# Two expert blocks at a time, and two scatter-adds under way, in a small mixture-of-experts layer

## The diff under test

TensorE's steps take two blocks j and j + 1: both wide halves of the first layers of blocks j + 2 and j + 3, both narrow halves, the transposes of blocks j + 4 and j + 5, then the second layers of j and j + 1. `HT` has four buffers; the two new ones lie where `SQ` and `X2` were. VectorE stages and takes tokens two blocks at a time and four ahead. Before the loop the first layers of blocks 0 and 1 and the transposes of blocks 2 and 3 are written out.

Scatter-adds have one semaphore for even and one for odd blocks, and GpSimd no longer waits for the one before. VectorE does, between bias and weight: block j waits for scatter-add j - 1 if its expert is another than that of block j - 1, and else for scatter-add j - 3. The value to wait for is made on the chip (`scatter_after`) and read into a register for each block from 3 on. Before the bias is added, VectorE waits as before for the scatter-add that last read the same `Y` buffer, j - 2. Even and odd blocks have spare rows of their own, so a second set is zeroed. Gathers are asked for eight blocks ahead of the scatter-add and not four, with four buffers as before.

```diff
-        HT = [carve(arena3, at3, HID).rearrange("p (k t) -> p k t", k=HC) for _ in range(2)]
+        HT = [v.rearrange("p (k t) -> p k t", k=HC) for v in (*(carve(arena3, at3, HID) for _ in range(2)),
+                                                              SQ[:, :, :].rearrange("p c d -> p (c d)"),
+                                                              X2[:, :, :].rearrange("p c d -> p (c d)"))]
...
+        def over_pairs(eng, step):
+
+            for j in range(0, XRING, 2):
                 step(j, j)
+            with eng.Fori(1, LOOP_END // XRING) as turn_no:
+                for r in range(0, XRING, 2):
+                    step(XRING * turn_no + r, r)
+            for j in range(LOOP_END, NBLK, 2):
                 step(j, j % XRING)
...
                             sp.wait_ge(zeros_set, 1)
-                            sp.dma_start(out[DUMP:DUMP + P, :], zeros[:, :]).then_inc(dump_in, 16)
+                            for i in range(2):
+                                sp.dma_start(out[DUMP + i * P:DUMP + (i + 1) * P, :], zeros[:, :]).then_inc(dump_in, 16)
...
-                pool.wait_ge(dump_in, 16)
+                pool.wait_ge(dump_in, 32)
+                for j in range(XRING, AHEAD):
+                    gather(j)
                 for j in range(NBLK):
-                    if j + XRING < NBLK:
-                        gather(j + XRING)
+                    if j + AHEAD < NBLK:
+                        gather(j + AHEAD)
                     pool.wait_ge(y_weighted, j + 1)
-                    if j >= 1:
-                        pool.wait_ge(scattered, 16 * j)
                     pool.indirect_dma_start(out, bass.IndirectOffsetOnAxis(ap=slot_dest[:, j:j + 1], axis=0), Y[j % 2], None,
-                                            compute_op=ALU.add).then_inc(scattered, 16)
+                                            compute_op=ALU.add).then_inc(scattered[j % 2], 16)
...
-                    wait_past(act, y_filled, j - 1)
+                        wait_past(act, y_filled, j - XRING + 1)
...
-                link(dve.tensor_scalar(slot_dump, tok, 0.0, dump_1[:, 0:1], ALU.is_equal, ALU.mult))
+                for i in range(2):
+                    odd = slice(i, NBLK, 2)
+                    last = dve.tensor_scalar(slot_dump[:, odd], tok[:, odd], 0.0, dump_1[:, i:i + 1], ALU.is_equal, ALU.mult)
+                link(last)
...
+                link(dve.tensor_tensor(changes, blk_expert_f[:, 1:NBLK], blk_expert_f[:, 0:NBLK - 1], ALU.not_equal))
+                dve.scalar_tensor_tensor(scatter_after[:, 1:NBLK], changes, 16.0,
+                                         landed_two[:, :, :].rearrange("o a b -> o (a b)")[:, 0:NBLK - 1], ALU.mult, ALU.add)
...
+                def weigh_output(j0, j, i):
                     e = dve.value_load(blk_expert[0:1, bass.ds(j, 1)], min_val=0, max_val=E - 1)
                     dve.wait_ge(y_filled, j + 1)
-                    wait_past(dve, scattered, 16 * (j - 1))
+                    wait_past(dve, scattered[i], 8 * j0)
                     dve.tensor_tensor(Y[i], y_ps[i], b2_b[:, bass.ds(e, 1), :].rearrange("p o d -> p (o d)"), ALU.add).then_inc(y_biased, 1)
                     dve.wait_ge(y_biased, j + 1)
+                    if not isinstance(j, int) or j >= 3:
+                        landed = dve.value_load(scatter_after[0:1, bass.ds(j, 1)], min_val=16, max_val=16 * NBLK)
+                        dve.wait_ge(scattered[1 - i], landed)
+                    elif j >= 1:
+                        dve.wait_ge(scattered[1 - i], 16 * ((j + 1) // 2))
                     dve.tensor_scalar(Y[i], Y[i], slot_weight[:, bass.ds(j, 1)], None, ALU.mult).then_inc(y_weighted, 1)
+
+                def step(j0, r0):
+                    later = pair(j0 + 4)
+                    for i, j in enumerate(later):
+                        stage(j, i)
+                    for i, j in enumerate(later):
+                        take_tokens(j, i)
+                    if isinstance(j0, int) and j0 == 0:
+                        gather_weights()
+                    for i, j in enumerate(pair(j0)):
+                        weigh_output(j0, j, i)
...
                 stage(1, 1)
                 split_weights()
                 take_tokens(1, 1)
-                for h in range(2):
-                    weigh_slots(h)
+                stage(2, 0)
+                weigh_slots(0)
+                stage(3, 1)
+                take_tokens(2, 0)
+                take_tokens(3, 1)
+                weigh_slots(1)
...
+                def step(j0, r0):
+                    later = pair(j0 + 2)
+                    for i, j in enumerate(later):
+                        first_wide(j, i)
+                    for i, j in enumerate(later):
+                        first_narrow(j, i)
+                    if isinstance(j0, int) and j0 == 0:
                         list_weights()
+                    for h, j in enumerate(pair(j0 + 4)):
+                        turn(j, r0 + h)
+                    for h, j in enumerate(pair(j0)):
+                        second_layer(j, h, r0 + h)
 
                 pe.wait_ge(lists_ready, 1)
                 turn(0, 0)
-                first_layer(0, 0)
+                first_wide(0, 0)
+                first_narrow(0, 0)
                 turn(1, 1)
+                first_wide(1, 1)
+                first_narrow(1, 1)
+                turn(2, 2)
+                turn(3, 3)
                 pe.wait_ge(w2_in, 16 * E)
-                over_blocks(pe, step)
+                over_pairs(pe, step)
```

More of the change, by code:

```diff
@@ L55 @@
 XRING = 4
+AHEAD = 8
+LOOP_END = 32
 W1W = HID + HID // 2
@@ L247, in build @@
         tile_no = sb("tile_no", [P, TILES], BF16)
-        dump_1 = sb("dump_1", [P, 1])
+        dump_1 = sb("dump_1", [P, 2])
+        landed_two = sb("landed_two", [1, (NBLK + 1) // 2, 2])
+        scatter_after = sb("scatter_after", [1, NBLK], I32)
         rt = {nm: sb(f"rt_{nm}", [P, TILES, E]) for nm in ("a", "b", "rest")}
@@ L278, in build @@
         blk_expert_f = carve(x_flat, x_at, NBLK)[0:1, :]
+        changes = carve(x_flat, x_at, NBLK - 1)[0:1, :]
         blk_expert = sb("blk_expert", [1, NBLK], I32)
@@ L338, in build @@
         hid_filled, hid_done, y_filled = sem("hid_filled"), sem("hid_done"), sem("y_filled")
-        y_biased, y_weighted, scattered = sem("y_biased"), sem("y_weighted"), sem("scattered")
+        y_biased, y_weighted = sem("y_biased"), sem("y_weighted")
+        scattered = [sem(f"scattered{i}") for i in range(2)]
         def wait_filled(e, k):
@@ L375, in wait_past, with pair @@
                 e.wait_ge(s_, v)
-        def over_blocks(eng, step):
-            tail = 3
-            for j in range(XRING):
+        def over_pairs(eng, step):
+            for j in range(0, XRING, 2):
                 step(j, j)
[L382 to L385, removed]
+            with eng.Fori(1, LOOP_END // XRING) as turn_no:
+                for r in range(0, XRING, 2):
+                    step(XRING * turn_no + r, r)
+            for j in range(LOOP_END, NBLK, 2):
                 step(j, j % XRING)
+        def pair(j):
+            return [j + h for h in range(2) if not isinstance(j, int) or j + h < NBLK]
         with nc.Block() as block:
@@ L624, in _ @@
                 act.activation(tag[:, :, 0, :], oh_blk, ACT.Copy, scale=row_base[:, 0:1]).then_inc(tags_ready, 1)
[L626 to L629, removed]
-                    wait_past(act, y_filled, j - 1)
[L631 to L634, removed]
+                def step(j0, r0):
+                    for h, j in enumerate(pair(j0)):
+                        e = act.value_load(blk_expert[0:1, bass.ds(j, 1)], min_val=0, max_val=E - 1)
+                        act.wait_ge(hid_filled, j + 1)
+                        wait_past(act, y_filled, j - XRING + 1)
+                        for hc in range(HC):
+                            last = act.activation(HT[r0 + h][:, hc, :], hid_ps[h][hc], ACT.Gelu,
+                                                  bias=b1_sb[:, bass.ds(e, 1), hc:hc + 1].rearrange("p o h -> p (o h)"))
+                        last.then_inc(hid_done, 1)
                 act.wait_ge(b1_in, 16)
                 act.wait_ge(lists_ready, 1)
-                over_blocks(act, step)
+                over_pairs(act, step)
             @block.vector
@@ L1106, in first_layer, with first_narrow @@
                                   start=hc % HB == 0, stop=False, skip_group_check=True)
+                def first_narrow(j, i):
                     for m in range(HB):
@@ L1120, in second_layer @@
                     for hc in range(HC):
-                        last = pe.matmul(y_ps[i], HT[i][:, hc, :], w2_sb[:, bass.ds(e, 1), hc, :].rearrange("p o d -> p (o d)"),
+                        last = pe.matmul(y_ps[i], HT[r][:, hc, :], w2_sb[:, bass.ds(e, 1), hc, :].rearrange("p o d -> p (o d)"),
                                          start=hc == 0, stop=hc == HC - 1)
```

20 lines of the change are left out of this document (7 added, 13 removed).

## The program it belongs to

```python
logits = xf @ gate_w.T
probs = softmax(logits)
top_w, top_i = top_k(probs, 2)
top_w = top_w / (sum(top_w) + 1e-9)
for each expert e and each of its tokens t:
    hidden = gelu(xf[t] @ w1[e] + b1[e])         # 192 -> 768
    final[t] += top_w * (hidden @ w2[e] + b2[e])  # 768 -> 192
h = h + final
```

## The kernel as it stood

| | |
|---|---|
| median of 3 runs | 648.37 us (639.27, 648.37, 650.65) |
| the profiled execution, its own time | 639.4 us |
| its span, first to last instruction | 637.6 us |
| mean granted TensorE clock | 0.943 of full speed |
| TensorE busy | 538.5 us (84%) |
| VectorE busy | 430.0 us (67%) |
| ScalarE busy | 341.5 us (54%) |
| GpSimd busy | 231.6 us (36%) |

### Its profile

One profiled execution on the slowest core, in us unless ns is written; L12 is line 12 of the kernel. 1 busy time (PEld: TensorE's weight loads), 2 busy tenths in 40 slices (PEclk: granted clock), 3 DMA queues, 4 the chain that ended last, 5 costly groups with the idle time before them and its releaser, 6 DMA issues.

```text
span 637.6 us, 11853 instructions
## 1 busy us (share of the span) xinstructions
PE 538.5 (84%) x3480; PEld 322.5 (51%) x3481; DVE 430.0 (67%) x859; ACT 341.5 (54%) x795; POOL 231.6 (36%) x281
## 2 busy tenths in 40 slices
PE   0658799988999899999998878426999999999990
PEld 0323323433344233533353332415999999999990
DVE  3489987888798999897678987376643434343420
ACT  1132676677788888788977856210333333334340
POOL 6860430417052150103113110003356666656541
PEclk9977999999999999999998999755999999999996
DMA  4182052135534180312333369822133232333321
GB/s 117 45 116 37 25 86 36 30 72 87 64 52 91 22 129 10 65 45 52 50 71 83 54 158 255 265 89 92 18 58 50 51 49 51 48 52 47 54 33 13
DMA packets 40562, 45.00 MB, mean 71 GB/s; under 512 B 10404, under 2 KB 34854, under 8 KB 40519
## 3 DMA queue, kind: packets, MB, share of 16 engines
q0 software_dynamic: 12864, 19.97, 18.5%
q1 hardware_dynamic: 27654, 24.52, 17.6%
HBM read 17.88 MB, written 7.60 MB: 40 GB/s over the span
## 4 chain that ended last, share of the span: by engine, by line
PE 63%; DVE 18%; issue 8%; DMA 6%; ACT 3%; POOL 0%; SPq 0%; POOLq 0%; DVEq 0%; ACTq 0%
PE psum L1121 11%; PE psum L973 10%; PE psum L1105 7%; DVE MX L745 5%; PE psum L1034 5%; PE psum L1010 5%; PE psum L1110 5%; PE psum L1041 4%; PE psum L1026 4%; DVE arena L759 4%; DMA result<-T,slot_dest 4%; PE psum L1063 3%; PE psum L998 2%; PE psum L1052 1%; ACT arena L596 1%
## 5 line engine op out<-in xcount | busy, mean ns | idle before, releaser
L596 ACT ACTIVATE arena<-psum 128x512 f32<-128x512 f32 x384 | 206.9, 615 | 42.5 <-PE psum L1034 27.5
L632 ACT ACTIVATE arena<-psum,b_sb 128x128 f32<-128x128 f32 x234 | 64.6, 375 | 127.2 <-PE psum L1110 127.2
L745 DVE TENSOR_REDUCE MX<-psum 128x1 f32<-128x512 f32 x192 | 123.4, 681 | 8.1 <-PE psum L1026 7.9
L759 DVE SCALAR_TENSOR_TENSOR arena<-arena 128x1024 f32<-128x1024 f32 x96 | 120.4, 1266 | 11.9 <-ACT arena L596 11.5
L973 PE MATMUL psum<-arena 128*17 128x512 f32 x768 | 102.0, 604 | 5.7 <-DVE arena L759 5.7
L511 POOL DMA_INDIRECT result<-T,slot_dest x39 | 68.6, 1759 | 73.8 <-DMA result<-T,slot_dest 50.9
L1121 PE MATMUL psum<-arena 128*128 x468 | 86.3, 335 | 0.0
L369 POOL DMA_DIRECT2D KS<-arena x72 | 36.8, 512 | 118.1 <-PE psum L1041 58.9
L1121 PEld LDWEIGHTS psum<-arena 128*128 128x128 f32 x468 | 75.0, 190 | 4.7
L1026 PE MATMUL psum<-late_stacks,arena 96*128 96x512 bf16 x144 | 57.5, 409 | 12.2 <-DMA late_stacks<-arena 7.3
L1041 PE MATMUL psum<-KS,QS 96*128 96x512 bf16 x192 | 66.4, 386 | 1.0 <-issue 0.5
(11 more groups left out here) (175 smaller groups left out, 643.0 us busy)
## 6 DMA issues: line engine op xcount, KB each, us to landing
late_stacks<-arena POOLq DMA_DIRECT2D x72, 64.0 KB, 4.3
QS<-arena SPq DMA_DIRECT2D x72, 64.0 KB, 3.6
KS<-arena POOLq DMA_DIRECT2D x72, 64.0 KB, 3.6
arena<-w SPq DMA_DIRECT2D x8, 576.0 KB, 8.1
arena<-arena SPq DMA_DIRECT2D x54, 64.0 KB, 4.4
arena<-w SPq DMA_DIRECT2D x8, 384.0 KB, 6.0
x_rows<-X SPq DMA_DIRECT2D x4, 384.0 KB, 2.5
result<-H SPq DMA_DIRECT2D x4, 384.0 KB, 3.1
```

Of the source, the lines that this page charges most:

```text
L596: act.activation((P1, P2)[ps][:, n % PRING, :], s, ACT.Exp, scale=(QSCALE, SIM_SCALE)[ps]).then_inc(done, 1)
L745: dve.tensor_reduce(MX[:, g % 2, CT * i + c:CT * i + c + 1], slot(k), AX_X, ALU.max).then_inc(freed[k % RING], 1)
L759: dve.scalar_tensor_tensor(p, p, 1.0, p, ALU.is_ge, ALU.mult).then_inc(masked, 1)
```

## A guess before measuring

TensorE, 4.58 us per block, was taken as the bound. Pairing saves 7.4 us, the start costs 2.1, leaving 5.3, of which 4.6 reach the end: 648.4 - 4.6 = 643.8 us on the median; range 633 to 652.

## Measured

Change in run time: -0.95%.

The changed kernel takes 640.39 us (median of 20 runs, 632.94 to 643.27), the kernel before 646.99 us in as many runs (639.27 to 650.65). The ratio is 0.9905 with a 95% interval of 0.9877 to 0.9934: some 6.1 us faster, about 1%, which counts as the same by the measure of 2%. The ratio leaves out runs more than 1.5% above the fastest of their kernel, so it isn't quite the quotient of the two medians. The forecast was 4.6 us and 643.8.

The account below looks back on a forecast made before the run.

Parts of the forecast that it names:

- The pairs: TensorE's loop: narrow mode entered 21 times, not 39, removing 18 x 0.41 = 7.4 us; a pair takes 8.75 us.
- the rival that they aren't: TensorE's loop: the mode change is not what costs, 4.58 us per block stay; 651.2 us on the median; chance 0.08.
- The start: Before block 2's first layer: TensorE newly waits about 2 us for VectorE's staging and tokens; counted as 2.1 us lost.
- the rival that had the largest chance behind the forecast: TensorE's clock falls to 1.2 GHz in the new wait at the start, costing 1.7 us; 645.5 us; chance 0.22.
- The waits at changes: VectorE's waits for landings where the expert changes: some 2.6 us longer at 7, 13, 27; cost to TensorE taken at 0.
- the cover: At 7, 13, 27 VectorE's next tokens end 3.9 us after the narrow halves; TensorE comes for them after 0.44 + 4.0.
- the rival that these waits reach TensorE: Three expert changes inside a pair delay TensorE, 7.8 us at most; 651.6 us on the median; chance 0.10.
- Late landings: Two scatter-adds under way land later; pairs wait above 5.0 us; at 6.0 us 662.7, 2.2% slower; chance 0.08.
- TensorE's sum: TensorE's last second layer ends 7.4 - 2.1 = 5.3 us earlier.
- The tail: Chain of scatter-adds 35, 36, 38 at the end: the last starts at 622.8, not 627.44; 4.6 of TensorE's 5.3 us arrive.
- Scatter-add 35 starts 0.8 later: Tail step: block 35 weighed at 611.2, its scatter-add starts 0.8 us later at 612.0 and lands at 615.5.
- a second bound just under the first: Row of scatter-adds, each 3.5 us to landing and about 0.8 to the next: a cycle of 4.3 us or more.

Follow-up runs that it names:

- e1: Changed kernel with wide, narrow, wide, narrow halves in a pair, the narrow ones no longer grouped; experts' part 191.1 us against 185.4, ratio to the kernel before 1.0008.
- e5: Changed kernel with block 2's tokens and stage 3 ahead of most weight products on VectorE before the loop; experts' part 183.9 us against 185.4.
- e9: Changed kernel with GpSimd's strict scatter-add order again, but waiting for the landing first and the weighed block second; experts' part 189.0 us.
- e3: Changed kernel with every block set as an expert change, so each VectorE weighing waits for the scatter-add before; experts' part 194.6 us, 650.94 us in all.
- e2: Changed kernel with GpSimd again letting each scatter-add wait until the one before has landed; experts' part 191.8 us, ratio to the kernel before 1.0024.
- e6: Changed kernel with empty blocks counted to the last expert, so block 36 is no change; experts' part 184.0 us against 185.4.
- e10: Kernel before the change with GpSimd's two waits swapped, landing first, weighed block second; experts' part 190.6 us against 191.4.

## Afterwards

### Why the prediction came out as it did

The range held, and the mechanism was right; the gain was forecast at 4.6 us and is 6.0 in the traces. Of the 3.4 us from 643.8 to 640.39 these are 1.4, and 1.4 are the level: the kernel before has a median of 646.99 in 20 runs and not 648.37. The other 0.6 lies within the spread of the runs.

**The pairs: right.** The forecast was 7.4 us, 8.75 for a pair. Measured 18 x 0.44 = 7.9, 8.71. e1 shows that the mode changes are the cause (0.39 of the 0.44 us); the rival that they aren't is false. The gain is not this term alone: without the freed scatter-adds it doesn't show (below).

**The start: right in kind, 0.7 us too large.** The forecast was 2.1 us, measured are 1.41, and e5 shows that it was VectorE's order. The clock didn't fall: it is 1.00 from 454.5 us to the end of the matrix work, so the rival that had the largest chance behind the forecast is false. A wait of 1.41 us lies on the side of the 1.52 us that left the clock alone before. So did 2.06 us in the tail of e9; behind 2.31 us in e3 and 4.08 us in e2 the clock fell, as behind the 2.19 us before.

**The waits at changes: right.** The timeline of VectorE's weighings shows gaps well above the usual 0.88 us or less at five blocks: the changes 7, 13, 27 (3.0 us each) and 36 (1.93), and block 1 (2.38) at the start. The row of block 27:

```profile
587.66 0.32 DVE L958 TENSOR_SCALAR T<-T,X 128x192 f32<-128x192 f32 x1 [3.01 <-DMA result<-T,slot_dest]
```

From 470 us to the tail TensorE has no idle time, so the cover held (a wait is some 2.1 us longer than usual, where I had 2.6), and the rival that these waits reach TensorE is false. What I missed is the tail: at block 36 the cover is gone, and TensorE waited 1.06 us.

**Late landings: false.** The rows of the scatter-add's line (answering to the earlier trace rows):

```profile
L525 POOL DMA_INDIRECT result<-T,slot_dest x39: 1549/1588/2132, 469.9 to 631.3; - x39
...
DMA to landing us min/median/max: 3.5/3.6/4.9
```

The second of a pair, issued beside the staging copies, takes up to 2.13 us to issue, and where it takes over 1.9 it lands after 3.9 to 4.2; the first takes 1.59 and lands after 3.5 to 3.65. This agrees with what the Trainium skill (SBUF — State Buffer, "SBUF: two separate sides") says of GpSimd's descriptors beside a copy on VectorE, but not with the 1.5 us that I worked out from it: 0.55 us is all the trace shows, and only one landing, 4.93 us, comes near the 5.0 from which pairs would have waited.

**TensorE's sum: near.** 7.9 - 1.4 - 1.1 = 5.4 us; its last second layer ends 5.1 earlier, where I had 5.3. Part of the last 0.3 is in how the waits are measured, from the modelled end of a matmul: e6 takes away a wait of 1.06 us, and its TensorE ends 1.23 earlier (180.83 against 182.06 us into the part). The rest I have not placed.

**The tail: this term was mis-sized.** The step that failed is "Scatter-add 35 starts 0.8 later". I took 0.8 us from a weighing to the start from the earlier trace rows, where it is the gap behind a *landing*, with a second wait ahead of the scatter-add. Without that second wait it is 0.28:

```profile
619.70 0.33 DVE T L958
620.03 0.27 issue
620.30 4.93 DMA result<-T,slot_dest
```

With after's times moved by 9.92 us onto before's, the chain is: scatter-add 35 starts 610.4 (forecast 612.0: TensorE, not yet delayed, is 1.1 us earlier than I had it, and the gap is 0.5 shorter); it lands 615.3 (615.5: it took 4.9 us and not 3.5); block 36's scatter-add starts 615.9 (616.8) and lands 619.4 (620.3); scatter-add 38 starts 621.4 (622.8). Three gaps of 0.5 to 0.7 us less (1.7 together) and 1.1 us from TensorE, less 1.4 for one slow landing, are the 1.4 us by which the forecast fell short. That one slow landing took back most of what the gaps gave is luck: without it the forecast would have fallen short by more.

**What I had left out** is that the strict order was as tight a bound as TensorE. I called it "a second bound just under the first", yet gave its removal no price of its own. e2 shows that without it the pairing would have brought nothing: 4.41 us per scatter-add against 4.36 that TensorE needs. That it is so tight hangs on the gap of 0.75 us behind a landing; with the other order of waits (e9) the pairing would have kept 2.4 us.

### What to carry to other kernels

When two bounds lie close together, price each part of a change against the other bound as well: here each half alone is worth nothing (with GpSimd's waits in their old order) and both are worth 6 us. An order that is needed only sometimes is best waited for only then, on an engine whose other work has slack; held for every block on VectorE it cost 9 us against the change. And a gap read ahead of an instruction belongs to the waits in front of it; it doesn't go along when those waits change.

### What the runs showed of the hardware that was not expected

**The order of two waits ahead of an indirect DMA is worth about 0.5 us.** The scatter-add starts 0.27 to 0.28 us after its only wait ends, or after the first of two if that ends last (up to 0.4 us where both end close together), but 0.75 to 0.8 us after the second of two if that ends last. e9 and e10 show that this follows the order in the program: in before, where the landing stands second, 35 of 38 scatter-adds start 0.75 to 0.81 us behind it; in e10, where the weighing stands second, 33 of 38 start 0.76 to 0.82 us behind that. What GpSimd does in that time no trace shows.

**An instruction fetch stands beside a slow landing.** The DMA view between the start and the landing of scatter-add 35 in after, and the issue's row:

```profile
q0 software_dynamic: 288, 0.20, 40.1%
q8 instruction: 1, 0.02, 1.8%
...
result<-T,slot_dest POOLq DMA_INDIRECT x1, 4.9
```

One packet of instructions, 16 KB, was moved from 622.7 us for 1.47 us. The 288 packets include those of scatter-add 34, which had not landed yet. Of scatter-add 35's 144 packets, 135 were done by 623.5 us; the last nine, which is one of 16 engines' share, followed one another from 624.1, right behind the packet of instructions. A scatter-add in the tail of e2 (started 614.76) with no such packet in its flight:

```profile
q0 software_dynamic: 144, 0.10, 25.4%
...
result<-T,slot_dest POOLq DMA_INDIRECT x1, 3.5
```

The two differ by 1.4 us, about the packet's own time. The twelve traces together bear it out. Of 449 scatter-adds with a landing on record, 392 have no packet of instructions between the end of their issue and their landing, and all of these land 1.8 to 2.1 us after that end. Eleven have one of 16 KB that starts 1.8 to 2.4 us after their own start, and these land 2.5 to 3.4 us after the end of their issue. Packets earlier or later than that mostly did no harm, and two late landings don't fit (5.5 us in e1, 4.5 in e3, where the packet came only near the end). Fetches were never moved on purpose, so the cause is argued from these traces and wasn't tried.
